# Convolving with image rows on partitions: image 0 ahead of the loop, images 1 to 3 inside it with scaled filters, turned back by transfers

**Profiler page.** One profiled execution on the slowest core, in us unless ns is written; L12 is line 12 of the kernel. 1 busy time (PEld: TensorE's weight loads), 2 busy tenths in 40 slices (PEclk: granted clock), 3 DMA queues, 4 the chain that ended last, 5 costly groups with the idle time before them and its releaser, 6 DMA issues.

```text
span 387.7 us, 8675 instructions; the slowest of 8 cores (375.7 to 387.7 us)
## 1 busy us (share of the span) xinstructions
PE 352.9 (91%) x2881; PEld 289.2 (75%) x2881; DVE 306.8 (79%) x949; ACT 266.7 (69%) x607; POOL 256.8 (66%) x340
## 2 busy tenths in 40 slices
PE   7696798998999989889999998999999999998985
PEld 2464577886887778778878886888788888886852
DVE  6379267653799989986899999899988888888695
ACT  1378248633887878776878886888788888885152
POOL 8145113002478898876979886898899989987141
PEclk9667799999999999996999999999999999999699
DMA  7998200000000000000000000300000030000016
GB/s 194 223 163 188 52 2 3 2 3 2 2 3 1 1 3 0 2 0 3 0 3 0 3 0 2 124 3 3 1 1 2 3 125 2 0 3 1 2 35 214
DMA packets 3335, 13.26 MB, mean 34 GB/s; under 512 B 1228, under 2 KB 2316, under 8 KB 2604
## 3 DMA queue, kind: packets, MB, share of 16 engines
q1 hardware_dynamic: 3292, 12.72, 13.7%
HBM read 7.91 MB, written 4.82 MB: 33 GB/s over the span
## 4 chain that ended last, share of the span: by engine, by line
PE 57%; DVE 11%; issue 9%; DMA 9%; POOL 8%; ACT 3%; SPq 2%; POOLq 0%; DVEq 0%; ACTq 0%
DMA shared<-in_circ 9%; PE p_out L779 4%; PE p_out L733 4%; PE p_tok L706 4%; PE p_hid L686 3%; PE p_out L686 3%; PE p_hid L687 3%; PE p_hid L688 3%; PE p_out L687 3%; PE p_out L688 3%; PE p_qkv L686 3%; PE p_qkv L687 3%; PE p_qkv L688 3%; PE p_ch L567 2%; PE p_root L640 2%
## 5 line engine op out<-in xcount | busy, mean ns | idle before, releaser
L461 POOL TENSOR_TENSOR hid_lo<-hid,hid_hi 128x448 fp32r<-128x448 f32 x55 | 62.4, 1154 | 0.7 <-ACT hid_hi L1282 0.7
L1275 ACT ACTIVATE hid<-p_hid,b 128x448 f32<-128x448 f32 x84 | 53.6, 638 | 7.4 <-PE p_hid L688 4.7
L1268 ACT ACTIVATE first<-p_qkv 112x192 f32<-112x192 f32 x112 | 36.7, 328 | 31.6 <-PE p_qkv L688 30.1
L1282 ACT CAST hid_hi<-hid 128x448 fp32r<-128x448 f32 x84 | 48.2, 574 | 7.1 <-PE p_out L688 6.2
L1411 POOL TENSOR_TENSOR ln_r<-ln_ve,pool_k 112x4 f32<-112x4 f32 x28 | 28.2, 1008 | 26.6 <-DVE ln_ve L997 26.0
L1420 POOL TENSOR_TENSOR xn_lo<-xn,xn_hi 96x448 fp32r<-96x448 f32 x28 | 31.9, 1139 | 10.6 <-ACT xn_hi L1252 10.5
L1013 DVE TENSOR_REDUCE ss<-first 112x32 f32<-112x384 f32 x56 | 30.6, 547 | 9.8 <-ACT first L1269 9.8
L686 PE MATMUL p_qkv<-w_qkv_lo,xn_hi 128*112 128x288 f32 x112 | 35.7, 319 | 0.0
L1269 ACT COPY first<-p_qkv 112x192 f32<-112x192 f32 x112 | 35.6, 318 | 0.0
L686 PE MATMUL p_out<-hid_lo,w_2p_hi 128*96 128x448 f32 x84 | 31.6, 377 | 3.3 <-issue 3.3
L467 POOL TENSOR_TENSOR shared<-shared,y 112x384 f32<-112x384 f32 x27 | 23.5, 876 | 16.5 <-DVE y L1054 16.5
(11 more groups left out here) (214 smaller groups left out, 1022.7 us busy)
## 6 DMA issues: line engine op xcount, KB each, us to landing
x<-in_x SPq DMA_DIRECT2D x3, 1176.0 KB, 22.7
out<-x SPq DMA_DIRECT2D x3, 1176.0 KB, 5.6
shared<-in_circ SPq DMA_DIRECT2D x2, 1176.0 KB
out<-x SPq DMA_DIRECT2D x7, 168.0 KB, 2.9
x<-in_x SPq DMA_DIRECT2D x3, 336.0 KB, 4.8
hid<-in_fc_w SPq DMA_DIRECT2D x2, 144.0 KB, 5.4
const<-in_consts SPq DMA_DIRECT2D x1, 208.0 KB, 5.5
x<-in_x SPq DMA_DIRECT2D x1, 168.0 KB, 6.5
```

What stands on the lines that cost most here:

```text
L461: ops.tensor_tensor(hid_lo[:, m], hid[:, m], hid_hi[:, m].bitcast(F32), ALU.subtract).then_inc(s_hid_lo[m], 1)
L1268: nc.scalar.activation(sqr[:, k, :], src[0:TOK, 0:2 * C], ACT.Square, scale=ROOT_SCALE)
L1275: nc.scalar.activation(hid[:, m], p_hid[:, 0:TILE], ACT.Silu, bias=b_1[:, m:m + 1]).then_inc(s_silu, 1)
L1282: nc.scalar.copy(hid_hi[:, m], hid[:, m]).then_inc(s_hid_hi, 1)
```

**Timings so far.**

| what | value |
| --- | --- |
| time, median (lowest to highest) of 3 | 383.5 us (383.47 to 404.92) |
| span of the profiled execution | 387.7 us |
| spans of the 8 cores in it | 375.7 to 387.7 us |
| TensorE busy | 352.9 us (91%) |
| VectorE, ScalarE, GpSimd busy | 306.8, 266.7, 256.8 us |
| bytes moved | 13.26 MB |

**Task.**

```python
# x: 32 x 96 x 56 x 56 float32; _gn is a group norm over 32 groups of channels
def _L0_conv_ref(x, weight, bias, meta_pe):          # weight: C x 1 x 56 x 1
    x = x + meta_pe                                   # meta_pe: 1 x C x 56 x 1
    x_cat = jnp.concatenate([x, x[:, :, :-1, :]], axis=2)
    out = conv_general_dilated(x_cat, weight, window_strides=(1, 1), padding='VALID', feature_group_count=dim)
    return out + bias[None, :, None, None]

x = x + _L0_conv_ref(_gn(x), ...)                     # a circular convolution along h, per channel
x = x + _L1_conv_ref(_gn(x), ...)                     # per token: qkv, linear attention, MLP, projection
```

**Modification.** The filter matmuls now have one whole image's w as columns (56), and the two row blocks of the array hold two sets of channels instead of two sets of columns. The image comes to its rows-on-partitions form by a transfer from HBM and is not normalised: the norm is put into the filter. For image 0 the raw filter is used, a 57th row adds the offsets, and the back turn multiplies by the norm's scale. For images 1 to 3 VectorE scales each channel's taps, with a 1 added for the residual; SyncE writes them to HBM and reads them back as a circulant, with the offsets as 57th row. Their result goes through HBM back to the form with channels on partitions, over the image. Quads, forward transposes, and the back turns of images 1 to 3 are gone. The convolution of the position term is done once on VectorE. Only image 0 is convolved in the opening; `PARTS` places the rest in six gaps of each slot (place 6 is slot 1).

```diff
-CONV_GROUPS = [[0, 1], [2, 3]]
...
+CONV_CH = 8
+
+HALVES_0 = ((0, 0, SECOND), (SECOND, SECOND, C))
+HALVES = ((0, 0, C // 2), (SECOND, C // 2, C))
+
+FILTER_ROWS = S + 1
+
+BLOCKS = [(0, 16), (16, 32), (32, 48), (48, 64)]
+
+R_TAPS, R_EYE, R_POS = 0, 2 * S, 4 * S
+R_COLS = R_POS + S
+
+G_COLS = 3 * S
+
+def halves(i):
+    return HALVES if i else HALVES_0
+
+def parts_of(i):
+    return (halves(i)[0][2] - halves(i)[0][1]) // CONV_CH
+
+
...
+GN_STEPS = {"in": ["aggr", "mean", "var", "offset"], "mid": ["aggr", "mean", "var", "shift"]}
...
-KEEP_FIRST, KEEP_LAST, KEEP_LATE = 16, 6, 2
-KEEP = dict(mean=4, var=3, fwd=1, conv=3, back=4)
+KEEP_FIRST, KEEP_LAST, KEEP_LATE = 16, 6, 0
+KEEP = dict(mean=4, var=4, conv=2, back=1)
...
+def opening():
+
+    aggr, mean, var, offset = gn_steps("in", 0)
+    steps = kept([("pos", 0)] + stats("in", 0) + [aggr, ("pos", 1), mean, ("pos", 2), var, offset] + conv_parts(0))
+    setups = {1: 0, 2: 1, 3: 2, 4: 3, 5: 4}
+    for q, back in enumerate(quads("back", 0)):
+        steps += kept([back]) + ([("setup", setups[q])] if q in setups else [])
+        steps += [("stats", "mid", 0, q - 1)] * (q > 0)
+    aggr, mean, var, shift = gn_steps("mid", 0)
+    next_image = stats("in", 1)
+    steps += [("stats", "mid", 0, QUADS - 1), aggr] + next_image[:2] + kept([mean]) + next_image[2:4] + kept([var]) + next_image[4:]
+    aggr_1, mean_1, var_1, filter_1 = gn_steps("in", 1)
+    return steps + [shift, aggr_1] + kept([mean_1, var_1]) + [filter_1, ("keep", KEEP_LAST)]
+
+FILL_GAPS = (1, 3, 4, 7, 9, 11)
+
+PARTS = [
+    (stats("in", 2), 6),
+    (conv_parts(1), 8),
+    (gn_steps("in", 2), 14),
+    (stats("in", 3), 18),
+    (gn_steps("in", 3), 25),
+    (stats("mid", 1), 26),
+    (gn_steps("mid", 1), 33),
+    (conv_parts(2), 37),
+    (conv_parts(3), 50),
+    (stats("mid", 2), 56),
+    (gn_steps("mid", 2), 63),
+    (stats("mid", 3), 72),
+    (gn_steps("mid", 3), 79),
 ]
...
+        rows_0 = shared[0:CTOK].rearrange("p n c -> p (n c)")[:, 0:S * SECOND].rearrange("p (w c) -> p w c", c=SECOND)
+        circ = sb("circ", [SECOND + FILTER_ROWS, SECOND, S])
...
+        xt_0 = sb("xt_0", [SECOND + FILTER_ROWS, SECOND, S])
+        xt_1, xt_2 = sb("xt_1", [SECOND + FILTER_ROWS, C // 2, S]), sb("xt_2", [SECOND + FILTER_ROWS, C // 2, S])
+        xt = [xt_0, xt_1, xt_2, xt_0]
...
+            sp.dma_start(vecs[:], vecs_d).then_inc(s_vecs, 16)
+            sp.dma_start(filt[:], filter_d).then_inc(s_vecs, 16)
             for p, (first, end) in enumerate(PIECES):
                 part = slice(TILE * first, TILE * end)
                 sp.dma_start(x1[:, 0, part], x_d[0, :, part]).then_inc(s_load0[p], 16)
                 if p == 1:
                     sp.dma_start(const[:], consts).then_inc(s_ident, 16)
-            for dst, src in [(vecs[:], vecs_d), (pe_c[:], pe_d)]:
-                sp.dma_start(dst, src).then_inc(s_vecs, 16)
+
+            def rows_of(i, low, high):
+                return x[i, low:high].rearrange("c h w -> h c w")
+
+            def ones(i):
+
+                for row, low, high in halves(i):
+                    sp.dma_start(xt[i][row + S:row + S + 1, 0:high - low], ones_d[:, 0:(high - low) * S]).then_inc(s_ones[i], 16)
+
+            def image_rows(i):
+
+                for row, low, high in halves(i):
+                    sp.dma_start(xt[i][row:row + S, 0:high - low], rows_of(i, low, high)).then_inc(s_xt[i], 16)
+
+            def scaled_filter(i):
+
+                sp.wait_ge(s_scaled, i)
+                sp.dma_start(scaled_d[i - 1], scaled[:, i - 1, :]).then_inc(s_scaled_d[i], 16)
+                sp.wait_ge(s_scaled_d[i], 16)
+                sp.wait_ge(s_conv, part_count(i - 1, parts_of(i - 1) - 1))
+                for row, low, high in halves(i):
+                    first = scaled_d[i - 1].offset + low * G_COLS
+                    sp.dma_start(circ[row:row + S, 0:high - low],
+                                 bass.AP(scaled_d.tensor, first + 1, [[1, S], [G_COLS, high - low], [1, S]])).then_inc(s_circ[i], 16)
+                    sp.dma_start(circ[row + S:row + S + 1, 0:high - low],
+                                 bass.AP(scaled_d.tensor, first + 2 * S, [[C * G_COLS, 1], [G_COLS, high - low], [1, S]])).then_inc(s_circ[i], 16)
+
+            def to_channels(i):
+
+                sp.wait_ge(s_conv_out, part_count(i, parts_of(i) - 1))
+                for row, low, high in halves(i):
+                    sp.dma_start(rows_d[i - 1, :, low:high], xt[i][row:row + S, 0:high - low]).then_inc(s_rows_d[i], 16)
+                sp.wait_ge(s_rows_d[i], 32)
+                last_row = rows_d[i - 1].offset + (S - 1) * C * S
+                sp.dma_start(x1[:, i, :].rearrange("c (h w) -> c h w", w=S),
+                             bass.AP(rows_d.tensor, last_row, [[S, C], [-C * S, S], [1, S]])).then_inc(s_rows[i], 16)
+
+            for b, (start, end) in enumerate(BLOCKS):
+                for row, low, high in HALVES_0:
+                    if low + start < high:
+                        sp.dma_start(circ[row:row + S, start:end], circ_d[:, low + start:low + end]).then_inc(s_block[b], 16)
+                        sp.dma_start(xt[0][row:row + S, start:end], rows_of(0, low + start, low + end)).then_inc(s_block[b], 16)
+                if b == 0:
+                    ones(0)
             for dst, src in weights:
                 sp.dma_start(dst, src).then_inc(s_const, 16)
             sp.dma_start(x1[:, 1, :], x_d[1]).then_inc(s_load[1], 16)
+            sp.wait_ge(s_offset, 1)
+            for row, low, high in HALVES_0:
+                sp.dma_start(circ[row + S:row + S + 1, 0:high - low], offsets[low:high, :]).then_inc(s_circ[0], 16)
+            image_rows(1)
+            ones(1)
             sp.dma_start(x1[:, 2, :], x_d[2]).then_inc(s_load[2], 16)
-            for r, col in enumerate(COLUMNS):
-                sp.dma_start(circ[col:col + S], circ_d).then_inc(s_circ[r], 16)
-            for i in range(3, B):
-                sp.dma_start(x1[:, i, :], x_d[i]).then_inc(s_load[i], 16)
+            scaled_filter(1)
+            image_rows(2)
+            ones(2)
+
+            sp.wait_ge(s_conv_pe, 1)
+            sp.dma_start(x1[:, 3, :], x_d[3]).then_inc(s_load[3], 16)
+            to_channels(1)
+            sp.wait_ge(s_back, quad_count(0, QUADS - 1))
+            image_rows(3)
+            ones(3)
+            for i in (2, 3):
+                scaled_filter(i)
+                to_channels(i)
 
...
-            def conv_fwd(i, q):
-
-                dst = bank_for(("fwd", i, q))
-                place, count = xg_place(i, q)
-                pe.wait_ge(s_xg[place], count)
-                for k in range(CH):
-                    src = xg[:, place, k].rearrange("p r h -> p (r h)")[:, 0:CTOK]
-                    mm = pe.transpose(dst[0:CTOK, C * k:C * k + C], src, ident[0:C, 0:C])
-                mm.then_inc(s_fwd, 1)
-
-            def conv(g, p):
-
-                dst = bank_for(("conv", g, p))
-                if p == 0:
-                    for i in CONV_GROUPS[g]:
-                        pe.wait_ge(s_fwd_out, quad_count(i, QUADS - 1))
-                    if g == 0:
-                        for r in range(len(COLUMNS)):
-                            pe.wait_ge(s_circ[r], 16)
-                w = WP * CONV_GROUPS[g][0]
-                N, n_ch = WP * len(CONV_GROUPS[g]), CONV_CH
-                if not is_early(("conv", g, p)):
+            def conv(i, p):
+
+                dst = bank_for(("conv", i, p))
+                if i == 0:
+                    b = next(b for b, (_, end) in enumerate(BLOCKS) if CONV_CH * p < end)
+                    pe.wait_ge(s_block[b], 64 if in_both(i, p) else 32)
+                    if p == 0:
+                        pe.wait_ge(s_ones[0], 32)
+                        pe.wait_ge(s_circ[0], 32)
+                elif p == 0:
+                    pe.wait_ge(s_xt[i], 32)
+                    pe.wait_ge(s_ones[i], 32)
+                    pe.wait_ge(s_circ[i], 64)
+                if not is_early(("conv", i, p)):
                     keep_clock(dst, KEEP_LATE)
 
                 pe.matmul(dst[0:C, 0:1], ident[0:C, 0:C], ident[0:C, 0:1], start=True, stop=True)
-                for k in range(n_ch):
-                    c = n_ch * p + k
-                    for r in COLUMNS:
-                        mm = pe.matmul(dst[r:r + S, N * k:N * k + N], circ[r:r + S, c, :], xt[r:r + S, c, w:w + N],
+                for j in range(CONV_CH):
+                    c = CONV_CH * p + j
+                    for row, _, _ in halves(i)[:2 if in_both(i, p) else 1]:
+                        mm = pe.matmul(dst[row:row + S, S * j:S * j + S], circ[row:row + FILTER_ROWS, c, :], xt[i][row:row + FILTER_ROWS, c, :],
                                        start=True, stop=True)
                 mm.then_inc(s_conv, 1)
 
...
 
                 dst = bank_for(("back", i, q))
                 if q == 0:
```

(162 more changed lines are left out.)

73 lines of the change are left out of this document (17 added, 56 removed).

**Outcome.** Run time went up by 17.0%.

The changed kernel took 448.1 us (447.32 to 451.56) beside 383.5 us before: ratio 1.170, 95% interval 1.164 to 1.175. It is slower by 64.6 us, far outside the forecast range of 366 to 402 us. The profiled execution has a span of 446.7 us.

The account below looks back on a forecast made before the run. Loads, then the chain of conv parts, back turns and first norm bound the opening, TensorE the loop; 383.5 - 16 (opening) + 14 (filter wait) = about 381 us; predicted 380 us, range 366 to 402.

Parts of the forecast that it names:

- the wait for image 3's filter: In the loop, between conv of images 2 and 3: TensorE stands about 14 us, 26 us of queued transfers against 12 us.
- the back turn of image 0: In the opening, after the first conv: seven back quads at 1.6 us, within a chain putting the loop at 73 us.
- the filling of the loop's slots: In the loop: TensorE about even, 18 conv parts of 1.0 to 1.2 us replacing 21 back quads of 0.65 us.
- The forecast chain of store, readback, filter store and filter load: On one queue in the loop: store 5, way back 8, filter store 3, load 8 and 2; 26 us.
- the thin transfer: Transfer in rows of 224 B, nine in the loop: between 5 us by bytes and 31 us by packets, taken as 8.
- TensorE's filling is about even, VectorE is about even: In the loop: both engines' work about unchanged; ScalarE gains 14 copies, some 7 us, and has room.
- The feared waits for image 1's statistics: Slower case: at 11 us per thin transfer, image 2 and image 1's statistics wait 15 us more; time about 402 us.
- the one for image 1's filter: In the loop: the waits for images 1 and 2 just fit if a thin transfer takes 8 us.
- One gain: In the opening: conv starts near 38 us instead of 42.2; the loop starts at 73 us, 16 us earlier.

**Why the prediction was wrong.**

The prediction was 380 us, within 366 to 402; the kernel took 448.1 us. It named one delay rightly, the wait for image 3's filter, and went wrong in three terms: the back turn of image 0, the filling of the loop's slots, and the size of that wait. The profiled run came to the loop 27 us later than forecast (99.8 us for 73), spent 25 us more than the old kernel in tiles 0 to 6 where no change was forecast, and 26 us more in tiles 7 and 8 where 14 were forecast. The two loop terms are measured against the old kernel's trace.

**Main cause: the back turn of image 0, 26 us of the 65.** This is the stage ahead of the loop in which TensorE turns image 0 from rows on partitions back to channels on partitions, in seven quads of eight columns of w. It was priced at seven quads of 1.6 us, 11 us. In the old kernel's trace that is the cadence of one quad and one conv part, and a quad was four wide transposes (120 rows, 96 columns) of 0.65 us together. The new one is eight columns of one transpose and one two-pass matmul, each of 56 rows and 64 or 32 columns: 24 instructions, 3.0 us at the full clock. This shape was in the diff and was not costed. On top, the granted clock fell from 1.0 to 0.5 within the first quad (0.6 to 2.9 us into the stage on the eight cores), and a quad became 4.4 us. The stage took 38 us. With seven of eight columns left out it took 12 us, and the kernel 421.9 us, 26.2 us less. With wide bf16 idle matmuls in their place, TensorE equally busy, the clock stood at 1.0 (seven cores throughout, the eighth again by 53 us) and the kernel took 432.0 us, 16.1 us less than the changed kernel. So both parts count: 16 us came back when the same TensorE time was spent at the full clock, in this stage and the norm behind it. The other 10 us are the least that this much TensorE time costs, since the clock had fallen in the run with the columns left out. The loop was forecast to start at 73 us and started at 99.8 us; with the columns left out it started at 75.3 us.

What brought the clock down is shown only in part. It stood at 0.50 with these narrow fp32 matmuls and at 1.00 with wide bf16 ones. It fell, too, with only one column of each quad left, and on one core of the run with wide ones before the first of these. So the first fall need not come from the many narrow matmuls; that it lasted through the stage went with the work in it. The old kernel kept 1.00 from 73 to 83 us with fp32 matmuls of 56x56 and transposes of 120x96 in turn. Width, data type and transposes were not varied one at a time.

Nor is the back turn the whole loss. With seven of its eight columns left out the loop started 14 us before the old one, and the kernel still took 39 us more than the kernel before: the rest is in the loop.

**The wait for image 3's filter: right mechanism, 19.7 us for 14.** The forecast chain of store, readback, filter store and filter load on one queue was 26 us and measured 27.9 us; the thin transfer was taken as 8 us and landed in 9.2 us. The larger miss was the distance it had to fit in: 12 us was assumed between the convs of images 2 and 3, and TensorE came to the second after 8.2 us. Behind the wait TensorE ran at half clock until about 219 us. With only the order on the queue changed the wait was 2.7 us and the kernel took 430.4 us, 17.7 us less. The amount of thin transfers was unchanged, so the order made the wait and not the bytes. The Trainium skill, "DMA: Bandwidth & Descriptors", section "Two DMAs through the same engine are not ordered", says that only a wait on the first transfer's semaphore orders a dependent one. The queue has two such waits in this chain, behind the store (7.1 us) and behind the filter's store (9.4 us, with the readback ahead of it); no run here leaves one out.

**"TensorE's filling is about even, VectorE is about even": near enough for the sum, wrong in the slots.** A slot is the time of one tile in the loop. Over the span TensorE's busy time grew by 13 us and VectorE's fell by 25 us. But the change places six conv parts of an image in one slot, and 14 statistics of 0.61 us and two norms in two and a half slots, where the old kernel spread its filling over the first twenty. VectorE was busy 10 us longer in tiles 3 to 6. Of its time there 6.6 us are two small instructions of the filter's scaling, which take 0.21 us elsewhere and ended here only when a GpSimd instruction beside them did; no run tested that link. Tiles 3 to 6 took 50.5 us instead of 34.2, with waits of up to 3.4 us on VectorE and a mean clock of 0.83 instead of 1.00. With image 3's statistics three slots later these tiles took 44.5 us at a clock of 0.92, and the kernel 443.8 us, 4.3 us less; the larger part of the 16.3 us is not explained by a run. The feared waits for image 1's statistics did not occur; the one for image 1's filter was 2.3 us.

**What stays open.** With the columns left out, the filter's order changed and the statistics later, all at once, the kernel took 408.8 us, 25.8 us above the kernel before. Its loop started 13 us before the old one, and its tiles 0 to 8 took 36 us longer. Of these 11.3 us are a wait that the two loop edits make together. The other 25 us, with half clock, waits and clustered conv parts, were not taken apart. Nor was a back turn tried that is both complete and wide.

Two errors recur: durations were taken from old rows for work of another shape, and the clock was assumed to stay where it was. One gain was real, if smaller than forecast: conv started 7 us earlier. The last 19 tiles with the tail took about what they had, 220.8 us for 222.9.

**What to carry to other kernels.**

Price a transpose by the number of its instructions and their rows and columns, not by its bytes: here 24 narrow instructions of 0.13 us replaced 4 wide ones of 0.16 us. Then look at the granted clock of the stretch: here it stood at half while the engine was fully busy. Where several dependent transfers share a queue, issue first the one whose consumer comes first; that alone was worth 17.7 us. When work moves from an engine's idle stage into a loop that is already full, compare the busy time slot by slot and not over the span.

**What the runs showed of the hardware.**

The clock stayed at 0.50 with TensorE busy in every microsecond (13.00 of 13.00 us on six of the eight cores from 53 to 66 us, clock 0.50 on all). Four wide bf16 matmuls more in each quad did not change that; with twelve or thirteen a quad, and one column between, the clock stood at 1.00. So the busy share of a profile page does not tell at which clock the time was spent. The Trainium skill, "TensorE: Matmul & The Clock Gate", section "What's actually happening", says that activity releases a throttle which is the default, and it names two levels. The rows agree on the two levels: around the fall in the changed kernel they go from 1.00 over 0.64, the stretch with the change in it, to 0.50. These runs add an engine that stood at the lower level without a pause.

An instruction of VectorE on 96x1 elements took 3.71 us once in the changed kernel and 2.88 us once, and 0.21 us the other two times. Where it was long, GpSimd worked without a gap beside it. VectorE first, then GpSimd:

```profile
132.82 3.71 DVE L984 SCALAR_TENSOR_TENSOR gn_level<-gn_far_in,gn_mv_in,filt_sum 96x1 f32<-96x1 f32 x1
```

```profile
132.93 0.55 POOL L1416 TENSOR_TENSOR gn_a_in<-gn_ve_in,pool_k 96x1 f32<-96x1 f32 x1
133.46 0.84 POOL L1487 TENSOR_TENSOR shared<-first,s_q 112x384 f32<-112x384 f32 x1
134.26 2.25 POOL L426 TENSOR_TENSOR hid_lo<-hid,hid_hi 128x448 fp32r<-128x448 f32 x2
```

It ended when the row of GpSimd instructions ended, at 136.5 us; the one of 2.88 us ended at 156.4 us, as did the GpSimd instruction beside it. The Trainium skill, "SBUF — State Buffer", section "SBUF: two separate sides", says that a VectorE instruction with two inputs in SBUF and a GpSimd instruction lock a port pair against each other for their whole length. The trace fits that, though here VectorE would have been kept out by several GpSimd instructions in a row. No run took the GpSimd work away to test it.
